# Mixture-of-experts row scatter divided between two programs, and a new order of VectorE's work in the experts' loop

## What was changed

Of the 64 indirect stores, 46 stay beside the FP4 weights, and the wait for their landing there goes. The other 18 are issued by GpSimd at the begin of the experts' program, and SyncE waits for all 64 ahead of the first load of rows, behind the loads of the first tile's weights. To keep the source tiles alive, their buffers live through both programs. At the begin of the experts' program VectorE makes all eight low halves of the first tile's weights, where GpSimd made four. In the loop, VectorE's part in each quarter of a tile is in another order: the previous tile's output (m = 1) and the low part of the turned tokens (m = 2) come ahead of the low half of the weights, and no longer behind it.

```diff
--- before.py
+++ after.py
@@ -1245,7 +1245,17 @@
 WHOLE = 2.0 ** 23
 
 
-def moe_route(nc, x_sb, ident, shift, rstd, route_in, filler_done, z_rows, x_sum, tile_expert, fp4_in, fp4_kept):
+BESIDE_FP4 = 46
+
+
+def scatter_rows(nc, z_rows, routed, c):
+    z, slot, scattered = routed
+    nc.gpsimd.indirect_dma_start(z_rows, bass.IndirectOffsetOnAxis(ap=slot[:, c:c + 1], axis=0),
+                                 z[:, c % NT, :], None).then_inc(scattered, 16)
+
+
+def moe_route(nc, x_sb, ident, shift, rstd, route_in, routed, filler_done, z_rows, x_sum, tile_expert, fp4_in,
+              fp4_kept):
 
 
     router_w, router_b, before_in, expert_in, tile_in = route_in
@@ -1261,8 +1271,7 @@
         ones = sb("ones", [P, P])
         expert = sb("expert", [P, E])
         tile_id = sb("tile_id", [P, SLOT_TILES])
-        slot = sb("slot", [P, TOPK * NT], U32)
-        z = sb("z", [P, NT, ZW])
+        z, slot, scattered = routed
         second_gate = sb("second_gate", [P, NT])
         zT = sb("zT", [P, 2, 2, KD, P])
         logits = sb("logits", [P, NT, E])
@@ -1295,7 +1304,6 @@
         gap_exp_ready = sem("gap_exp")
         chosen_ready = sem("chosen")
         ranked = sem("ranked")
-        scattered = sem("scattered")
         regated = sem("regated")
         x_kept = sem("x_kept")
         chain_sem = sem("chain")
@@ -1437,19 +1445,17 @@
 
         def scatter(pool):
             pool.wait_ge(filler_done[0], filler_done[1])
-            for c in range(TOPK * NT):
+            for c in range(BESIDE_FP4):
                 if c == NT:
                     pool.wait_ge(scattered, 16 * NT)
                     nc.gpsimd.tensor_copy(first_gate, second_gate[:, :]).then_inc(regated, 1)
                     pool.wait_ge(regated, 1)
-                nc.gpsimd.indirect_dma_start(z_rows, bass.IndirectOffsetOnAxis(ap=slot[:, c:c + 1], axis=0),
-                                             z[:, c % NT, :], None).then_inc(scattered, 16)
-            pool.wait_ge(scattered, 16 * TOPK * NT)
+                scatter_rows(nc, z_rows, routed, c)
 
         fp4_weights(nc, ident, fp4_in, fp4_kept, scatter)
 
 
-def moe_experts(nc, ident, tile_expert, weights, z_rows, x_sum):
+def moe_experts(nc, ident, tile_expert, routed, weights, z_rows, x_sum):
 
 
 
@@ -1575,6 +1581,7 @@
             load_b1(0, 0)
             load_b2(0, 0)
             load_weights(0, 0)
+            sp.wait_ge(routed[2], 16 * TOPK * NT)
             load_tokens(0, 0)
             load_weights(1, 1)
             load_tokens(1, 1)
@@ -1621,8 +1628,8 @@
                     reached(pool, added, i * ST * 16)
                     keep(i + 1, half + r, 1 - r)
 
-            for s in range(1, 2 * PIECES, 2):
-                low_odd(0, 0, s)
+            for c in range(BESIDE_FP4, TOPK * NT):
+                scatter_rows(nc, z_rows, routed, c)
             keep(0, 0, 0)
             over_tiles(pool, body)
             add_rows(SLOT_TILES - 1, (SLOT_TILES - 1) % 2)
@@ -1676,15 +1683,15 @@
 
         @block.vector
         def _(dve):
-            def low_even(i, r, s):
+            def low(i, r, s):
                 if s < PIECES:
                     dve.wait_ge(w1_high, i * PIECES + (s + 1))
-                    done = w1_even
+                    done = (w1_even, w1_odd)[s % 2]
                 else:
                     if s == PIECES:
                         reached(dve, h_used, (i - 1) * HC)
                     dve.wait_ge(w2_high, i * PIECES + (s - PIECES + 1))
-                    done = w2_even
+                    done = (w2_even, w2_odd)[s % 2]
                 nc.vector.tensor_tensor(pieces(w1_lo[r], w2_lo[r], s), pieces(w1_raw[r], w2_raw[r], s),
                                         pieces(w1_hi[r], w2_hi[r], s).bitcast(F32), ALU.subtract).then_inc(done, 1)
 
@@ -1718,15 +1725,15 @@
                 for m in range(HC // 2):
                     high_h(i, m)
                     low_h(i, m)
-                    if not last:
-                        low_even(i + 1, 1 - r, 2 * m)
                     if not first and m == 1:
                         output(i - 1, half - 1 + r, 1 - r)
                     if not last and m == 2:
                         low_z(i + 1, 1 - r)
-
-            for s in range(0, 2 * PIECES, 2):
-                low_even(0, 0, s)
+                    if not last:
+                        low(i + 1, 1 - r, 2 * m)
+
+            for s in range(2 * PIECES):
+                low(0, 0, s)
             low_z(0, 0)
             over_tiles(dve, body)
             output(SLOT_TILES - 1, (SLOT_TILES - 1) // 2, (SLOT_TILES - 1) % 2)
@@ -1814,22 +1821,26 @@
             pass
 
 
-        nowhere = sb("nowhere", [P, ST, ZW])
-        rows = z_rows.rearrange("(i t p) w -> t p i w", t=ST, p=P)
-        third = SLOT_TILES // FILLS
-        fill = [[(rows[t][:, n * third:(n + 1) * third, :],
-                  nowhere[:, t, :].unsqueeze(1).broadcast_to([P, third, ZW]), filler) for t in range(ST)]
-                for n in range(FILLS)]
         with ExitStack() as layer:
+            nowhere = layer.enter_context(nc.sbuf_tensor("nowhere", [P, ST, ZW], F32))
+            rows = z_rows.rearrange("(i t p) w -> t p i w", t=ST, p=P)
+            third = SLOT_TILES // FILLS
+            fill = [[(rows[t][:, n * third:(n + 1) * third, :],
+                      nowhere[:, t, :].unsqueeze(1).broadcast_to([P, third, ZW]), filler) for t in range(ST)]
+                    for n in range(FILLS)]
             weights = AttentionWeights(nc, layer, "l0", (wq0, wk0, wv0, wo0), (bq0, bk0, bv0, bo0))
             first_stage(nc, x_sb, shift, rstd, x_in, x_load, 0, [(ident, identity, ident_load)], weights, "a0", nowhere)
             attention(nc, x_sb, ident, shift, rstd, context_t, weights, "l0", fill)
         layernorm_stats(nc, x_sb, shift, rstd, "f0")
         with ExitStack() as layer:
             tile_expert = layer.enter_context(nc.sbuf_tensor("tile_expert", [1, SLOT_TILES], I32))
-            moe_route(nc, x_sb, ident, shift, rstd, (router_w, router_b, before, expert, slot_tile),
-                      (filler, 16 * ST * FILLS), z_rows, x_sum, tile_expert, (w_gate, w_up, w_down), fp4_kept)
-            moe_experts(nc, ident, tile_expert, (w1, b1, w2, b2), z_rows, x_sum)
+            with ExitStack() as routing:
+                routed = (routing.enter_context(nc.sbuf_tensor("r_z", [P, NT, ZW], F32)),
+                          routing.enter_context(nc.sbuf_tensor("r_slot", [P, TOPK * NT], U32)),
+                          routing.enter_context(nc.semaphore("r_scattered")))
+                moe_route(nc, x_sb, ident, shift, rstd, (router_w, router_b, before, expert, slot_tile), routed,
+                          (filler, 16 * ST * FILLS), z_rows, x_sum, tile_expert, (w_gate, w_up, w_down), fp4_kept)
+                moe_experts(nc, ident, tile_expert, routed, (w1, b1, w2, b2), z_rows, x_sum)
             with nc.semaphore("experts_last") as last:
                 pass
             with nc.Block() as block:
```

## What the kernel has to compute

```python
def _moe_forward(x, router_w, router_b, w1, b1, w2, b2, top_k=2):
    logits = jnp.einsum('bsd,de->bse', x, router_w) + router_b
    top_vals, top_idx = jax.lax.top_k(logits, top_k)
    keep = jax.nn.one_hot(top_idx, E, dtype=logits.dtype).sum(-2) > 0
    gating = jax.nn.softmax(jnp.where(keep, logits, NEG_INF), axis=-1)
    ...
    h = jax.nn.relu(jnp.einsum('td,edh->eth', xf, w1) + b1[:, None, :])
    y = jnp.einsum('eth,ehd->etd', h, w2) + b2[:, None, :]
    return jnp.einsum('etd,te->td', y, gf).reshape(B, S, D)

x = x + _L0_xattn_ref(_layernorm(x), ctx_512, ...)
x = x + _L0_ffn_ref(_layernorm(x), ...)      # the mixture of experts
x = x + _L1_xattn_ref(_layernorm(x), ctx_512, ...)
x = x + _L1_ffn_ref(_layernorm(x), ...)      # FP4 network
```

## Where the time went without the edit

| | before |
|---|---|
| median of 3 runs | 2057.31 us (2055.37 to 2058.89) |
| profiled execution | 2058.33 us, span 2056.4 us |
| PE, DVE, ACT, POOL busy over the span | 83%, 74%, 58%, 38% |
| 770 to 1240 us (experts' loop): PE, DVE, ACT, POOL busy | 434.73, 353.43, 327.16, 321.17 of 470 us |
| the same stretch: granted TensorE clock, DMA share | 1.00, 0.72 |
| load of a tile's rows (`e_z<-z_rows`), issue to landing, median | 2.6 us |
| GpSimd's issue of one indirect store of rows, 645 to 655 us | 1.41 to 2.14 us |
| the same, 671 to 711 us | 0.96 us |

### One profiled run, no edit

The page is one execution under the profiler, slowest core; times in us unless marked ns, Lnnn a source line. Parts: engine busy times, 40 slices in busy tenths (PEclk is TensorE's granted clock), DMA queues, the critical chain, the costliest instruction groups (busy, mean ns, idle before and its releaser), DMA issues. The chain is left out here.

```text
span 2056.4 us, 32834 instructions
## 1 busy us (share of the span) xinstructions
PE 1702.9 (83%) x11268; PEld 1197.8 (58%) x11268; DVE 1520.9 (74%) x2642; ACT 1187.8 (58%) x1774; POOL 788.4 (38%) x609
## 2 busy tenths in 40 slices
PE   2999999999451069999999992699999999579997
PEld 1444444444441069999999992344444444279997
DVE  4788888876537067777777774488888888489996
ACT  2477777767110056677667761277777776356553
POOL 3222322220007656677676663211222220035553
PEclk9699999999655589999999996599999999789998
DMA  5744444463204377777777764544444442200000
GB/s 161 208 120 110 120 121 116 120 177 85 84 17 163 113 242 209 206 207 205 210 211 213 215 169 107 138 120 122 125 114 119 124 116 56 88 6 16 21 21 21
DMA packets 180357, 262.96 MB, mean 128 GB/s; under 512 B 19488, under 2 KB 115232, under 8 KB 180256
## 3 DMA queue, kind: packets, MB, share of 16 engines
q1 hardware_dynamic: 155872, 232.65, 38.4%
q0 software_dynamic: 14304, 18.69, 5.0%
q10 hardware_dynamic: 10080, 10.30, 1.9%
HBM read 168.90 MB, written 92.16 MB: 127 GB/s over the span
## 5 line engine op out<-in xcount | busy, mean ns | idle before, releaser
L547 DVE TENSOR_REDUCE mx_l<-side_bank_l 128x1 f32<-128x512 f32 x1024 | 653.2, 685 | 134.4 <-PE side_bank_l L638 123.3
L473 ACT ACTIVATE probs_l<-s_bank_l 128x1024 f32<-128x1024 f32 x512 | 502.8, 1023 | 125.1 <-PE s_bank_l L629 120.7
L638 PE MATMUL side_bank_l<-ks_l,qs_l 48*128 48x512 f32 x1024 | 388.3, 483 | 26.7 <-DMA ks_l<-rowsK_l 23.1
L638 PEld LDWEIGHTS side_bank_l<-ks_l,qs_l 48*128 48x128 f32 x1024 | 168.9, 191 | 294.5 <-DVE mx_l L547 170.4
L629 PE MATMUL s_bank_l<-qs_l,ks_l 49*128 49x512 f32 x1024 | 271.3, 442 | 5.0 <-DMA qs_l<-mrow_l 3.5
L1594 POOL TENSOR_TENSOR e_w_lo<-e_w_raw,e_w_hi 128x512 fp32r<-128x512 f32 x156 | 240.5, 1555 | 85.5 <-ACT e_w_hi L1640 83.8
L647 PE MATMUL o_bank_l<-probs_l,v_ones_l 128*32 128x512 f32 x2048 | 272.9, 606 | 0.1
L1640 ACT ACTIVATE e_w_hi<-e_w_raw 128x512 fp32r<-128x512 f32 x312 | 193.5, 622 | 60.6 <-DMA e_w_raw<-w_dram 60.6
L1652 ACT ACTIVATE e_h_bank<-e_h_bank,e_b 128x256 f32<-128x256 f32 x312 | 139.2, 446 | 113.6 <-PE e_h_bank L1739 113.6
L1709 DVE CAST e_h_hi<-e_h_bank 128x512 fp32r<-128x512 f32 x156 | 107.1, 687 | 120.9 <-ACT e_h_bank L1652 120.9
L1688 DVE TENSOR_TENSOR e_w_lo<-e_w_raw,e_w_hi 128x512 fp32r<-128x512 f32 x156 | 137.7, 883 | 60.6 <-ACT e_w_hi L1640 60.6
(11 more groups left out here) (235 smaller groups left out, 3577.5 us busy)
## 6 DMA issues: line engine op xcount, KB each, us to landing
e_w_raw<-w_dram SPq DMA_DIRECT2D x78, 1024.0 KB, 7.6
qs_l<-rowsQ_l SPq DMA_DIRECT2D x128, 192.0 KB, 3.5
ks_l<-rowsK_l SPq DMA_DIRECT2D x128, 192.0 KB, 4.4
rowsK_l<-k_hi_l SPq DMA_DIRECT2D x64, 256.0 KB
rowsQ_l<-q_hi_l SPq DMA_DIRECT2D x64, 256.0 KB
z_rows<-nowhere ACTq DMA_DIRECT2D x6, 1677.0 KB, 14.5
e_z<-z_rows SPq DMA_DIRECT2D x39, 258.0 KB, 2.6
rowsK_l<-k_lo_l SPq DMA_DIRECT2D x32, 256.0 KB
```

Source lines behind the costliest of these rows:

```text
L473: nc.scalar.activation(probs[:, kt, 2 * pl:2 * pl + 2, :], s_bank[u % 2][:, :, :], ACT.Exp, scale=SCALE).then_inc(over("E"), 1)
L547: nc.vector.tensor_reduce(mx[:, g, at:at + 1], bank_of["X", (g, j), b][:, :], AX_X, ALU.max).then_inc(over("RX"), 1)
L638: nc.tensor.matmul(bank_for(b, "X", g, j)[:, :], qs[rows_of, 2 * g + pl, t * P:(t + 1) * P], ks[rows_of, 2 * g + pl, :], start=True, stop= ...
```

## Forecast, written ahead of the run

The prediction took TensorE to set the pace in the experts' loop and GpSimd's stores, beside the FP4 weights, to bound the start. Gains of 32 and 6 us summed to 38 us off: 2019 us, range 2008 to 2035.

## Measured

New time over old: 0.984, so faster.

The changed kernel takes 2025.23 us (median of four runs, 2020.38 to 2031.72) against 2058.10 us before (four runs, 2055.37 to 2061.75). The ratio is 0.984, with a 95% interval of 0.9813 to 0.9867, so 27 to 38 us less. The forecast was 2019 us.

A forecast was written before the change was run, and what follows sets the result against it.

The forecast's parts named there:

- 32 us in the experts' loop: Experts' loop: VectorE's output put first takes 0.85 us off each TensorE wait, over 38 tiles, 32 us in all.
- 6 us from issuing 18 of the 64 row stores: Start of the experts: first turning 7 us earlier, counted as 6 because weight loads and VectorE's low halves may slow stores.
- the wait that the prediction aimed at: Experts' loop: TensorE waits for VectorE's output before turning the next tokens, 1.0 us in each of 36 tiles, 36.3 us.
- 0.85 us of each wait: Experts' loop: VectorE's output should come 0.94 us earlier; 0.85 us of each TensorE wait is taken as gone.
- the delayed low half of the weights had slack: Experts' loop: VectorE, ScalarE and GpSimd are each busy at most three quarters, so the low half behind the output can wait.
- the first turning 7 us earlier: Start of the experts: first turning of tokens near 723 or 724 us, where it was 730.73 us.
- the border between the two programs: Start of the experts: the border should come near 690 us, with 22.7 us of store issue moved behind it.
- The landing behind the last store: Start of the experts: the last store, issued near 713 us, lands 6.6 us later.
- the rows came 2.6 us after their issue: Start of the experts: rows, no longer queued behind 2 MB of weights, come about 3.5 us after the stores' landing.
- The 18 stores: Start of the experts' program: eighteen stores at 1.26 us each move 22.7 us of GpSimd's issue behind the border.
- The slower outcome: Start and loop: stores take 1.2 us more each, 22 us in all, delayed hidden values stall TensorE; 2072 us, slower 0.03.

## Looking back

### Why the prediction was right, and where it missed

The prediction said that the kernel would be 38 us faster, at 2019 us: 32 us in the experts' loop from putting VectorE's output of the previous tile ahead of a low half of the weights, and 6 us from issuing 18 of the 64 row stores in the experts' program. Measured were 2025.23 us, 33 us less (27 to 38). The direction was right, and the wait that the prediction aimed at did shrink, but both parts were mis-sized: the loop gave 24.7 us and the start 10.2. That the gain is only 5 us off is in part luck, as the loop fell 7 us short and the start came out 4 us over.

**The main cause.** TensorE waited 1.0 us in each tile for VectorE to read the previous output out of the PSUM bank into which the next tokens are turned. With the output ahead of the low half, that wait fell from 36.3 to 10.1 us, and the loop (first turning to last output) from 516.0 to 491.3 us. With this order alone put into the kernel before, the loop took 490.7 us and the kernel 1.26% less (ratio 0.9858 to 0.9891). So the order is some three quarters of the gain. With the order put back and the rest of the change kept, the loop took 515.5 us.

**Where the other 11 us of the loop went.** The prediction took 0.85 us of each wait as gone and said that the delayed low half of the weights had slack, as VectorE, ScalarE and GpSimd were busy for at most three quarters of the loop. This step failed. TensorE can do the loop in 480.2 us, which three experiments reach, with no wait in it. The changed kernel takes 491.3, of which 10.1 us are the rest of the same wait. It comes about in this way:

- SyncE issues the rows and then 2 MB of weights once GpSimd has copied the row numbers of a tile. In the changed kernel the weights are issued 1 to 2 us ahead of GpSimd's indirect adds (1152.40 and 1154.08), which then land in 7.3 us instead of 4.1. GpSimd's next copy waits for that landing, 3.0 us in each tile, and the next load waits for the copy.
- GpSimd is thereby late, and in each tile one pair of its subtractions lies over one of VectorE's low halves, which is held until the pair has ended, for up to 3.37 us; before the change 32 of 33 such low halves were let in between the two subtractions and took 0.7 us. The mean of all low halves rose from 861 to 1320 ns. That took VectorE from 323.91 to 398.18 us busy of the 430 between 770 and 1200 us, which is 93%, so the delay is handed on to the output.

With the weights issued ahead of the rows, and nothing else changed, the adds landed in 4.1 us, one low half in each tile was held for some 2.35 us, the wait was gone, and the loop took 480.3 us (2015.37 us in all, one run). With GpSimd's subtractions cut to 8 of 512 columns it took 480.2 us, though the adds still landed late. Either one removes the loss.

TensorE never waited for GpSimd in the loop of the changed kernel, so GpSimd's lateness can reach it only by way of VectorE or of the loads that GpSimd's copy releases. The loads are not it: with the subtractions cut short ScalarE waited for weights nearly as long (3.8 us against 4.9), and nothing was lost. What is not separated is how much the longer hold of VectorE costs and how much GpSimd's lateness in general, since cutting the subtractions short takes away both.

With GpSimd's copy moved out of the way of the landing, but the weights still behind it, the loop stayed at 490.8 us: the adds landed in 8.0 us, ScalarE waited 39.6 us for weights, and TensorE again 9.1 us for VectorE's output, though the low halves took only 1154 ns. There the late weights cost what the held low halves cost in the changed kernel.

What ties the late landing to the weights is that the order of SyncE's two loads alone undoes it; how the DMA engines share out the two was not measured. By the Trainium skill, DMA: Bandwidth & Descriptors, section Queues, rings and completion order, a DMA engine goes round between the queues that it has work for, a packet at a time, and by that rule adds that are issued close behind large loads take longer; the trace agrees in direction (4.1 us when they are issued 3 to 5 us behind the last load of weights, 7.3 us when some 1 us behind it).

Only some of VectorE's instructions were held: the low halves of the weights, with two inputs from SBUF, went from 861 to 1320 ns, while the high and low parts of the hidden values, with an input from PSUM, stayed at 0.68 to 0.69 us beside the same GpSimd work. The Trainium skill states this in SBUF — State Buffer, section SBUF: two separate sides: VectorE with two SBUF inputs and GpSimd reading SBUF take an exclusive lock on one pair of ports, and the other one stands. The trace agrees in kind: 682 ns for the low half where GpSimd's subtractions are cut short, and up to 3.37 us over a pair of them.

**The start of the experts.** The prediction put the first turning 7 us earlier and counted 6; it came 10.2 us earlier, measured from GpSimd's copy of the gates in the middle of the stores (60.6 us before, 50.4 after). Three terms of the sum were off. The prediction put the border between the two programs near 690 us, less than 2 us behind the point at which 46 stores would have ended (710.9 less 22.7); GpSimd stood there for 4.75 us (697.33 to 702.08), where two stores otherwise follow each other after 0.30 us. The landing behind the last store was 1.55 us (725.47 to SyncE's load of rows at 727.02), not 6.6, which had been read at another place, in the middle of the stores. And the rows came 2.6 us after their issue, not 3.5. Measured from the copy, the border came out 3 us worse than forecast, the landing 5 us and the rows 1 us better. The 18 stores took 23.4 us for 22.7 expected, so VectorE's low halves and the weight loads beside them hardly slowed them. With the split of the stores alone, VectorE's loop in its old order, the stage was 49.9 us long and the kernel 0.35% faster (ratio 0.995 to 0.9979).

**The slower outcome** that the prediction named (each store slowed by 1.2 us, and TensorE waiting for hidden values instead) did not come: two of the 18 stores took longer than 0.97 us (1.22 and 1.50), and TensorE never waited for hidden values in the loop.

**What is left** is 2 us: the two parts add up to 34.9 us, and the medians differ by 32.9. This was not traced, and the four runs of the changed kernel lie 11 us apart. Code that the change leaves alone can move the total by that much: up to the copy of the gates, the profiled execution of the changed kernel took 679.3 us, against 669 to 675 us in seven other profiled executions, with the granted TensorE clock at 0.60 on average from 100 to 130 us.

### What to carry to other kernels

When an instruction is put later to clear a path, its slack is not read from the busy share of its engine. Look for what that engine collides with at the new place, and for closed chains (here copy, load, adds, landing, copy) that fall out of step once the tile gets shorter. When a load waits for a small piece of work of another engine, order the queue so that the large transfer does not hang on it: here the order of two lines was worth 11 us of the loop (491.3 to 480.3 us, one run). And a term of a sum (a landing, a border) is good only for the place at which it was read.

### What the runs showed of the hardware

- VectorE's subtraction of 128x512 with both inputs in SBUF takes 682 ns with next to no GpSimd subtraction beside it. When it starts during the first of two back-to-back subtractions of GpSimd, it either ends between the two (0.68 to 1.09 us) or is held through both and ends 0.56 us after the second (2.17 to 3.37 us). In the kernel before it was let in 32 times of 33, in the changed kernel 26 times of 60, and with the weights ahead of the rows in none of 35. Which of the two happens was not worked out.
- Indirect adds of 128 rows of 1 KB, two in each tile, landed in 4.1 us (median) when the first was issued 3 to 5 us behind the last load of the tile's 2 MB of weights, in 7.3 us when some 1 us behind it, and in 8.0 us when the weights were issued up to 0.6 us behind the first add.
- A border between two programs cost GpSimd 4.75 us between two of its indirect stores, against 0.30 us between their neighbours.
